# A four-layer graph network: last norm's scaling on ScalarE, old share on GpSimd, third layer's end per graph, new orders

**Profiler page.** One profiled execution on the slowest core, in us unless ns is written; L12 is line 12 of the kernel. 1 busy time (PEld: TensorE's weight loads), 2 busy tenths in 40 slices (PEclk: granted clock), 3 DMA queues, 4 the chain that ended last, 5 costly groups with the idle time before them and its releaser, 6 DMA issues.

```text
span 91.8 us, 1564 instructions; the slowest of 8 cores (91.0 to 91.8 us)
## 1 busy us (share of the span) xinstructions
PE 79.6 (87%) x517; PEld 72.3 (79%) x517; DVE 63.9 (70%) x200; ACT 53.2 (58%) x125; POOL 51.8 (56%) x93
## 2 busy tenths in 40 slices
PE   3996998999997999979999999999999999995000
PEld 3984887898994789748999999999999998994000
DVE  0825458979487868686997997035916978898990
ACT  4111573746877998998965789967026418634100
POOL 6996639788987898899998601980000020020350
PEclk9999999999999999999999999999999999999955
DMA  2789999982000000000000000000000001001003
GB/s 36 191 224 318 296 273 331 341 281 94 6 0 4 4 0 0 7 0 0 0 0 0 0 7 0 0 0 0 0 0 0 7 0 57 0 4 57 0 0 114
DMA packets 2460, 6.08 MB, mean 66 GB/s; under 512 B 274, under 2 KB 1042, under 8 KB 2324
## 3 DMA queue, kind: packets, MB, share of 16 engines
q1 hardware_dynamic: 2448, 5.98, 20.9%
q10 hardware_dynamic: 4, 0.01, 0.1%
HBM read 5.46 MB, written 0.52 MB: 65 GB/s over the span
## 4 chain that ended last, share of the span: by engine, by line
PE 59%; DVE 12%; POOL 9%; DMA 7%; ACT 4%; issue 4%; POOLq 1%; SPq 1%; DVEq 0%
PE bank L1301 20%; PE bank L1341 14%; DMA x_adjt<-in_x_adj_t 7%; POOL rstd L371 5%; PE bank L1129 4%; DVE bn L772 2%; PE bank L1249 2%; PE bank L1277 2%; PE bank L1190 2%; POOL var_eps L365 1%; PE bank L1258 1%; DVE room L783 1%; PE bank L1120 1%; PE bank L1123 1%; PE bank L1114 1%
## 5 line engine op out<-in xcount | busy, mean ns | idle before, releaser
L382 POOL TENSOR_TENSOR rstd<-var_eps,minus_half 128x2 f32<-128x2 f32 (+1 forms) x5 | 3.3, 668 | 24.2 <-DVE var_eps L976 24.1
L1301 PE MATMUL bank<-conv_h,w_hi 128*128 128x256 f32 x52 | 15.1, 291 | 0.0
L1301 PE MATMUL bank<-conv_l,w_hi 128*128 128x256 f32 x52 | 14.7, 283 | 0.0
L1301 PE MATMUL bank<-conv_h,w_lo 128*128 128x256 f32 x52 | 14.7, 283 | 0.0
L357 POOL TENSOR_TENSOR w_lo<-w_raw,w_hi 128x384 fp32r<-128x384 f32 (+1 forms) x13 | 13.1, 1033 | 0.0
L1301 PEld LDWEIGHTS bank<-conv_h,w_hi 128*128 128x128 f32 x52 | 9.9, 190 | 0.0
L1301 PEld LDWEIGHTS bank<-conv_h,w_lo 128*128 128x128 f32 x52 | 9.8, 189 | 0.1
L1301 PEld LDWEIGHTS bank<-conv_l,w_hi 128*128 128x128 f32 x52 | 9.8, 189 | 0.0
L371 POOL TENSOR_TENSOR rstd<-var_eps,minus_half 128x2 f32<-128x2 f32 x12 | 9.3, 776 | 0.5
L398 POOL TENSOR_TENSOR room<-room 96x512 f32<-96x512 f32 x4 | 5.6, 1403 | 5.2 <-ACT room L544 5.2
L594 ACT ACTIVATE room<-bank 128x512 f32<-128x512 f32 (+1 forms) x5 | 2.6, 512 | 6.9 <-PE bank L1341 6.9
(11 more groups left out here) (150 smaller groups left out, 248.8 us busy)
## 6 DMA issues: line engine op xcount, KB each, us to landing
x_adjt<-in_x_adj_t SPq DMA_DIRECT2D x4, 384.0 KB, 7.0
w_raw<-in_w_split SPq DMA_DIRECT2D x1, 1280.0 KB, 14.0
adj<-in_adj SPq DMA_DIRECT2D x2, 512.0 KB, 12.8
w_raw<-in_w_split SPq DMA_DIRECT2D x1, 576.0 KB, 15.7
mask<-in_mask SPq DMA_DIRECT2D x2, 256.0 KB, 12.0
out_x<-room SPq DMA_DIRECT2D x3, 128.0 KB, 1.7
w_all<-in_w_full SPq DMA_DIRECT2D x1, 320.0 KB, 8.2
out_x<-room SPq DMA_DIRECT2D x2, 64.0 KB, 1.8
```

Source lines behind the costliest of these rows:

```text
L1301: op = pe.matmul(out.rearrange("p (g n) -> p g n", g=2), block_of(wp, w), part[which][:, :, k:k + half], start=(at == 0 and n == 0 and gro ...
```

**Starting point.**

| what | value |
|---|---|
| time, median of 3 runs | 93.97 us (93.97 to 94.43) |
| profiled execution: its time | 93.58 us |
| its span, slowest core | 91.8 us (all cores 91.0 to 91.8) |
| TensorE busy | 79.6 us, 87% |
| VectorE busy | 63.9 us, 70% |
| ScalarE busy | 53.2 us, 58% |
| GpSimd busy | 51.8 us, 56% |
| chain that ended last, by engine | PE 59%, DVE 12%, POOL 9%, DMA 7%, ACT 4% |

**Reference program.**

```python
def _layernorm(x, eps=1e-05):
    return (x - mean(x)) / sqrt(var(x) + eps)

x = _layernorm(x + prelu(adj @ (x @ W) + bias))                       # layer 0
x = _layernorm(x + (relu(((1 + eps) * x + adj @ x) @ W1 + b1) @ W2 + b2))   # layer 1
x = _layernorm(x + softmax(((x @ W) @ x.T) * adj, masked) @ x)        # layer 2
# layer 3
xc = x.T
h = relu(bn1(conv1x1(xc)))
h = bn2(conv1d(h, 17 taps, pad 8))
x_conv = relu(h + xc).T
s = x @ w_se.T + b_se
A = exp(-squared_distances(s)) * adj
x_nmp = A @ relu(x @ w_msg.T + b_msg)
gi = concat(x_conv, x_nmp) @ w_ih.T + b_ih
gh = x @ w_hh.T + b_hh
r = sigmoid(gi_r + gh_r); z = sigmoid(gi_z + gh_z)
nn_ = tanh(gi_n + r * gh_n)
x = _layernorm(x + (1.0 - z) * nn_ + z * x)
```

**Modification.** The scaling of the last norm goes to ScalarE for all steps but the last, with a minus mean and a shift that GpSimd computes; the old share goes from VectorE (one instruction) to GpSimd (two). At layer 3's beginning, where the normed output of layer 2 is turned and split, the transposes, the high and low parts, the 1x1 convolution and its activation are done per graph. The lists of all engines are put in a new order. The core of the diff:

```diff
+        ON_VECTOR = (b, 3, 4)
...
             def rsqrt3(p, lo, hi):
 
-                pool.wait_ge(sem("var3"), step(p, lo, hi))
+                count = step(p, lo, hi)
+                if (p, lo, hi) != ON_VECTOR:
+                    pool.wait_ge(sem("stats3"), count)
+                    pool.tensor_scalar(p.minus_mean3[:, lo:hi], p.stats[:, 3, lo:hi, 0], -1.0, None, ALU.mult)\
+                        .then_inc(sem("minus_mean3"), 1)
+                pool.wait_ge(sem("var3"), count)
                 pool.tensor_tensor(p.rstd[:, 3, lo:hi], p.var_eps[:, 3, lo:hi], minus_half[:, 0:hi - lo], ALU.pow)\
                     .then_inc(sem("rstd3"), 1)
+                if (p, lo, hi) != ON_VECTOR:
+                    pool.wait_ge(sem("minus_mean3"), count)
+                    pool.wait_ge(sem("rstd3"), count)
+                    pool.tensor_tensor(p.shift3[:, lo:hi], p.minus_mean3[:, lo:hi], p.rstd[:, 3, lo:hi], ALU.mult)\
+                        .then_inc(sem("shift3"), 1)
+
+            def old_share(p, lo, hi):
+
+                count = step(p, lo, hi)
+                pool.wait_ge(sem("gates"), count)
+                pool.tensor_scalar(p.x_share[:, lo:hi, :], p.gates[:, lo:hi, P:2 * P], 3.0, None, ALU.add)\
+                    .then_inc(sem("z_three"), 1)
+                pool.wait_ge(sem("z_three"), count)
+                pool.tensor_tensor(p.x_share[:, lo:hi, :], p.x_share[:, lo:hi, :], p.x3[:, lo:hi, :], ALU.mult)\
+                    .then_inc(sem("x_share"), 1)
...
             rsqrt3(a, 0, 2)
+            old_share(a, 2, 4)
+            old_share(b, 0, 2)
+            old_share(b, 2, 3)
+            old_share(b, 3, 4)
             rsqrt3(a, 2, 4)
             rsqrt3(b, 0, 2)
             rsqrt3(b, 2, 3)
...
+            def norm3(p, lo, hi):
+                act.wait_ge(sem("shift3"), step(p, lo, hi))
+                for i in range(lo, hi):
+                    act.activation(p.out[:, i, :], p.y3[:, i, :], ACT.Identity, bias=p.shift3[:, i:i + 1],
+                                   scale=p.rstd[:, 3, i:i + 1]).then_inc(sem("scaled_rows"), 1)
...
-            def old_share(p, lo, hi):
-
-                dve.wait_ge(sem("gates"), step(p, lo, hi))
-                dve.scalar_tensor_tensor(out=p.x_share[:, lo:hi, :], in0=p.gates[:, lo:hi, P:2 * P], scalar=3.0,
-                                         in1=p.x3[:, lo:hi, :], op0=ALU.add, op1=ALU.mult).then_inc(sem("x_share"), 1)
...
-            def turn_x3(p):
-                for k in range(blocks):
-                    pe.wait_ge(sem(f"x3_g{k // tiles}"), tiles * p.k + k % tiles + 1)
-                    op = pe.transpose(block_of(p.bank[:, 0, :], k), p.x3[:, k, :], ident[:, :])
+            def turn_x3(p, g):
+                for t in range(tiles):
+                    pe.wait_ge(sem(f"x3_g{g}"), tiles * p.k + t + 1)
+                    op = pe.transpose(block_of(p.bank[:, g, :], t), p.x3[:, tiles * g + t, :], ident[:, :])
                 op.then_inc(sem("x3t_ps"), 1)
...
+                split(p.bank[:, 2 + g, 0:nodes], C1, p.x3h[:, graph(g)], p.x3l[:, graph(g)], "x3_parts", 2 * p.k + g + 1)\
+                    .then_inc(sem("conv1"), 1)
...
             score_masks(a, 1)
             turn_x2(b, 0)
             scores(a, 1)
-            queries(b, 0)
             turn_x2(b, 1)
             turn_expo(a, 0)
+            queries(b, 0)
+            queries(b, 1)
+            attend(a, 0)
+            turn_expo(a, 1)
             score_masks(b, 0)
             scores(b, 0)
-            turn_expo(a, 1)
-            attend(a, 0)
-            queries(b, 1)
+            score_masks(b, 1)
             attend(a, 1)
+            scores(b, 1)
             turn_expo(b, 0)
-            score_masks(b, 1)
-            scores(b, 1)
+            turn_x3(a, 0)
             attend(b, 0)
-            turn_x3(a)
+            turn_x3(a, 1)
             turn_expo(b, 1)
-            conv1(a)
+            conv1(a, 0)
+            conv1(a, 1)
             attend(b, 1)
```

More of the change, by code:

```diff
@@ L156, in __init__ @@
                 self.minus_mean = own("minus_mean", [P, 4, tiles])
-                self.shift = own("shift", [P, 4, tiles])
+                self.shift = own("shift", [P, 3, tiles])
+                self.minus_mean3, self.shift3 = own("minus_mean3", [P, blocks]), own("shift3", [P, blocks])
                 self.u0, self.relu0, self.z0 = slot(0), slot(1), slot(2)
@@ L258, in store @@
             def store(p, lo, hi):
-                sp.wait_ge(sem("out_rows"), blocks * p.k + hi)
+                if (p, lo, hi) == ON_VECTOR:
+                    sp.wait_ge(sem("out_rows"), hi - lo)
+                else:
+                    sp.wait_ge(sem("scaled_rows"), blocks * p.k + hi)
                 sp.dma_start(out_d[p.k][:, lo:hi, :], p.out[:, lo:hi, :]).then_inc(sem("stored"), 16)
@@ L401, in _ @@
             constants()
-            ones(a)
             bias_rows()
@@ L409, in _ @@
             rsqrt(0, a, 1)
-            zero_edges(b)
+            ones(a)
+            zero_edges(a)
             add_self(b, 0)
-            ones(b)
             rsqrt(0, b, 0)
@@ L415, in _ @@
             rsqrt(0, b, 1)
+            ones(b)
             rsqrt(1, a, 0)
@@ L421, in _ @@
             rsqrt(1, b, 1)
-            conv_parameters()
             low_weights(0)
             low_weights(1)
+            conv_parameters()
             low_weights(2)
@@ L427, in _ @@
             rsqrt(2, a, 0)
+            low_weights(4)
             rsqrt(2, a, 1)
-            low_weights(4)
             low_weights(5)
@@ L434, in _ @@
             low_weights(8)
+            zero_edges(b)
+            rsqrt(2, b, 1)
             low_weights(9)
             multiply_factors(a, "right")
-            rsqrt(2, b, 1)
+            low_weights(10)
             multiply_factors(a, "left")
-            low_weights(10)
             multiply_factors(b, "right")
             low_weights(11)
+            multiply_factors(b, "left")
             low_weights(12)
-            multiply_factors(b, "left")
+            old_share(a, 0, 2)
             rsqrt3(a, 0, 2)
+            old_share(a, 2, 4)
+            old_share(b, 0, 2)
+            old_share(b, 2, 3)
+            old_share(b, 3, 4)
             rsqrt3(a, 2, 4)
@@ L517, in norm2, with high_x3, copy_x3t, hidden_conv @@
                 scaled(2, p, p.x3, p.y2(0), "x3_g0")
[L519 to L531, removed]
+            def high_x3(p, g):
+                act.wait_ge(sem("x3t_ps"), 2 * p.k + g + 1)
+                act.activation(p.x3h[:, graph(g)], p.bank[:, g, 0:nodes], ACT.Copy).then_inc(sem("x3_high"), 1)
+            def copy_x3t(p, g):
+                act.wait_ge(sem("x3_parts"), 2 * p.k + g + 1)
+                act.activation(p.x3t[:, graph(g)], p.bank[:, g, 0:nodes], ACT.Copy).then_inc(sem("x3t"), 1)
+            def hidden_conv(p, g):
+                act.wait_ge(sem("conv1"), 2 * p.k + g + 1)
+                if p.k == 0 and g == 0:
                     act.wait_ge(sem("vectors"), 1)
@@ L620, in _ @@
             norm0(a)
+            positive_part(b, 0)
             copy_u0(b, 1)
-            positive_part(b, 0)
+            positive_part(b, 1)
             copy_u1(a, 0)
-            positive_part(b, 1)
             copy_u1(a, 1)
             hidden(a, 0)
+            norm0(b)
             hidden(a, 1)
-            norm0(b)
             copy_u1(b, 0)
-            high_weights(0)
             copy_u1(b, 1)
@@ L633, in _ @@
             hidden(b, 0)
+            high_weights(0)
             copy_x2t(a, 0)
             hidden(b, 1)
+            copy_q(a, 0)
             copy_x2t(a, 1)
-            copy_q(a, 0)
             high_weights(1)
+            copy_q(a, 1)
             high_weights(2)
-            copy_q(a, 1)
             norm1(b)
@@ L643, in _ @@
             negate_max(a, 0)
-            copy_x2t(b, 0)
             exponentials(a, 0)
             exponentials(a, 1)
-            copy_q(b, 0)
+            copy_x2t(b, 0)
             copy_x2t(b, 1)
+            copy_expo_t(a, 0)
             negate_max(a, 1)
@@ L651, in _ @@
             exponentials(a, 3)
-            copy_expo_t(a, 0)
+            copy_q(b, 0)
+            high_weights(4)
             copy_expo_t(a, 1)
+            copy_q(b, 1)
+            high_weights(5)
+            high_weights(6)
+            high_weights(7)
             negate_max(b, 0)
             exponentials(b, 0)
-            copy_q(b, 1)
             exponentials(b, 1)
-            high_weights(4)
+            norm2(a)
             copy_expo_t(b, 0)
-            high_weights(5)
-            high_weights(6)
-            norm2(a)
             negate_max(b, 1)
+            high_x3(a, 0)
             exponentials(b, 2)
             exponentials(b, 3)
-            high_x3(a)
+            high_x3(a, 1)
             copy_expo_t(b, 1)
-            high_weights(7)
-            copy_x3t(a)
-            hidden_conv(a)
+            hidden_conv(a, 0)
+            hidden_conv(a, 1)
+            copy_x3t(a, 0)
+            copy_x3t(a, 1)
```

(208 more changed lines are left out.)

17 lines of the change are left out of this document (5 added, 12 removed).

**Outcome.** The kernel now needs 1.5% more time.

The changed kernel takes 95.23 us (median of 4, 94.96 to 95.71) against 93.97 us for the kernel before (median of 4, 93.77 to 94.43): the ratio is 1.0146, with a 95% interval of 1.0106 to 1.0186. It is about 1.3 us slower by the medians, 1.4 us by the ratio, and the forecast was 93.7 us. Where the text gives a mean span of the eight cores, it is taken over all executions of a kernel but the few of a slower state, in which some cores were granted a lower clock: it is 92.71 us for the changed kernel and 91.2 to 91.3 us for the kernel before in each session, and it varies less than the time of the slowest core.

The account below looks back on a forecast made before the run. TensorE was taken to bound the kernel from about 42 us to its last matmul at 83.93 us, then a tail; 0.5 us won at the join less some 0.3 us in the tail took 93.97 to 93.7 us, range 92.8 to 94.8.

Parts of the forecast that it names:

- 0.5 us won at the join: Between second and third layer: per-graph work and new orders win 0.5 us of TensorE's 0.53 and 0.40 us gaps.
- The mechanism of the tail: After the last gate tanh: GpSimd's scaling factors queue behind the last old share, ending at 89.4 us against 89.15; some 0.3 us lost.
- The old share of one tile: GpSimd's tail queue after the last gate tanh: an add and a product, estimated at 0.8 us with hand-overs.
- VectorE's way from TensorE's last matmul to the last variance: Tail: VectorE's own stretch shrinks by about 0.9 us, mostly by moving work ahead of the last tanh.
- The forecast's case for a slower kernel: Tail and join: 0.3 us of queue, about 0.5 us of slowing, no join win give 94.8 us; chance of over 0.5% slower 0.27.
- VectorE and GpSimd slow each other: Slower case, in the tail where GpSimd is nearly full for 5 us: about 0.5 us of slowing.
- the join might win nothing: Slower case, between second and third layer: none of the 0.5 us taken as won comes.

**Why the prediction was wrong.**

The forecast was 93.7 us, 0.3 us faster, by 0.5 us won where the second and third layer join and 0.3 us lost in the tail. The changed kernel took 95.23 us, 1.46% above the kernel before (95% interval 1.06 to 1.86%).

- **The main cause was left out of the sum: the new lists for layers 0 and 1.** The forecast named two places where the change acts, the join and the tail, and counted nothing for the start. With the start of GpSimd, ScalarE and TensorE put back in the changed kernel, the loss fell from 1.46% to 0.51% (interval 0.04 to 0.97%), so the start is about 0.9 us of it. Most of that is the moved fills: GpSimd fills two tiles just when VectorE scales layer 0's norm, VectorE's two instructions take 1.50 us in place of 0.61, and TensorE waits. With the fills alone put back the loss fell from 1.46% to 0.93% (0.49 to 1.38%), with overlapping intervals, but the mean span of the eight cores fell from 92.71 to 91.84 us (to 91.61 with the whole start put back), and TensorE's stretch from layer 1's first matmul to its last of all from 71.53 to 70.38 us, where the kernel before has 70.37. Moved alone in the kernel before, with nothing else changed, the fills made it 1.93% slower (interval 1.53 to 2.32%), 94.0 to 95.6 us. The delay in layer 1 is the same in both: 7.48 us from its first graph to its last in the kernel before, 8.69 in the changed kernel, 8.75 with the fills alone moved.
- **"0.5 us won at the join" failed.** TensorE's gaps in the two stretches that it was taken from were 0.93 us before and 1.00 us after: the per-graph work and the new orders moved them, and GpSimd, still splitting weights when the statistics of layer 2's norm were ready, made one longer. With start and tail both put back, so that only the join and the order from layer 2 on were left of the change, the kernel took 93.72 us against 94.0, a ratio of 0.9989 (0.996 to 1.0018): no gain that the time can tell from none; the mean span of the cores hints at 0.2 us.
- **The mechanism of the tail was right, its size too small.** GpSimd's queue behind the last old share sets the end, as forecast: from the end of the last gate tanh to the last scaling 85.41 to 90.77 = 5.36 us, forecast 5.1 us, before 4.81 us. The old share of one tile takes 1.06 us there, not 0.8. Not in the sum was ScalarE's queue: two scalings and a tanh now stand ahead of the last gate tanh, which starts 0.24 us after its matmuls in place of 0.04. From TensorE's last matmul to the end of the last scaling the tail went from 5.58 to 6.33 us, 0.75 us in place of 0.3; behind the last scaling the program ends about 0.2 us sooner. The runs give about 0.6 us for the whole: a ratio of 1.0051 with the old start and the new tail, and 0.9989 once the tail and its order were put back too. VectorE's way from TensorE's last matmul to the last variance was forecast to shrink by 0.9 us and shrank by 0.2 (4.39 to 4.19 us); as GpSimd came later still, this did not set the end.
- **The forecast's case for a slower kernel was half right.** "VectorE and GpSimd slow each other" was given for the tail; it happened at 14 us, in a stretch not looked at. That the join might win nothing was part of the same case. The ratios add up: 0.95% for the start, 0.62% for the tail and 0.11% won by the rest give the 1.46%.
- **What stays open:** what ScalarE's and TensorE's other new orders in layers 0 and 1 cost beside the fills. The times with and without them (0.93% and 0.51% of loss) have intervals that overlap, and the mean spans say about 0.2 us. Open too is why the fills moved alone cost somewhat more time (1.6 us) than the 1.3 us by which they delay TensorE in layer 1.

**What to carry to other kernels.**

When a diff reorders every engine's list, walk it from its first line: a fill that moves by a few calls can land beside a scaling of VectorE that TensorE waits for, and here this cost more than the named parts of the change. Keep GpSimd's long fills away from VectorE's scalings, as the list before did: its first ran at 1.45 us, before VectorE had any work on the graphs, and its second at 15.34 us beside VectorE's statistics, which took 0.49 us as elsewhere. When work goes to an idle engine, sum its queue from the last input to the last output, and when undoing it, undo the order of the other engines with it: with the old work back but one tanh still in the new order, the last gate tanh began 0.66 us after its matmuls, and the tail was only 0.15 us shorter than the changed one.

**What the hardware showed that was not expected.**

VectorE did not get its turn between two GpSimd fills: the first scaling, started 0.09 us behind the first fill, ended only after both (its 1432 ns in the row below run from 13.94 to 15.37 us, the fills until 15.30), so what it loses is the run of fills and not one of them. The two scalings of that stretch by source line, shortest, median and longest in ns:

```profile
L830 DVE TENSOR_SCALAR room<-room,stats,rstd x2: 1237/1334/1432, 13.9 to 14.2; 128x128 f32<-128x128 f32 x2
```

In GpSimd's queue the add of the old share took 0.86 us for 128x256 elements and the product 0.73 us, though the add reads one tile and the product two; in the kernel after's timeline of GpSimd:

```profile
72.36 0.86 POOL L405 TENSOR_SCALAR room<-room 128x256 f32<-128x256 f32 x1 [6.88 <-ACT room L625]
73.31 0.73 POOL L408 TENSOR_TENSOR room<-room,x 128x256 f32<-128x256 f32 x1
```
